# Softmax weights read where TensorE leaves them, and attention's head sums and weighings in groups of four steps

**Profile.** One profiled execution on the slowest core, in us unless ns is written; L12 is line 12 of the kernel. 1 busy time (PEld: TensorE's weight loads), 2 busy tenths in 40 slices (PEclk: granted clock), 3 DMA queues, 4 the chain that ended last, 5 costly groups with the idle time before them and its releaser, 6 DMA issues. The chain is left out here.

```text
span 4663.2 us, 67721 instructions
## 1 busy us (share of the span) xinstructions
PE 3656.5 (78%) x17983; PEld 2819.7 (60%) x17984; DVE 2830.8 (61%) x7798; ACT 1935.3 (42%) x5274; POOL 2370.6 (51%) x2470
## 2 busy tenths in 40 slices
PE   8577877877778799989989994777777777766693
PEld 4355655655556589979974443555555555545593
DVE  5378888888888855511112213777777777785456
ACT  2254444544445333323323334555555555436231
POOL 5456666766676434500012215666666666636441
PEclk9788888888888899989989996777777767775796
DMA  6546666666666431111114445444444444424346
GB/s 212 184 136 180 175 179 180 177 174 180 173 183 174 116 128 40 35 55 37 36 52 174 182 169 167 146 141 143 141 145 146 146 144 146 144 71 165 114 133 208
DMA packets 266461, 656.43 MB, mean 141 GB/s; under 512 B 52764, under 2 KB 140984, under 8 KB 250408
## 3 DMA queue, kind: packets, MB, share of 16 engines
q0 software_dynamic: 128768, 394.47, 29.5%
q1 hardware_dynamic: 130328, 251.92, 15.5%
q10 hardware_dynamic: 7056, 6.43, 0.4%
HBM read 521.34 MB, written 131.29 MB: 140 GB/s over the span
## 5 line engine op out<-in xcount | busy, mean ns | idle before, releaser
L278 POOL DMA_INDIRECT attn_KV<-kv_tab,attn_stage x880 | 942.1, 1071 | 468.9 <-issue 239.5
L1844 POOL DMA_INDIRECT rel_V<-h_tab,rel_stage x880 | 874.0, 993 | 480.1 <-issue 238.5
L1947 PE MATMUL rel_SP<-rel_V,rel_OH 128*128 128x264 f32 x1760 | 679.3, 525 | 40.9 <-issue 30.2
L379 PE MATMUL attn_QP<-node,attn_OHT 128*128 x1760 | 557.0, 446 | 45.4 <-issue 32.1
L391 PE MATMUL attn_SP<-attn_KV 128*128 128x264 f32 x1760 | 502.9, 412 | 52.3 <-issue 29.3
L2014 DVE TENSOR_TENSOR node<-node,rel_SP 128x264 f32 x880 | 368.6, 419 | 287.7 <-DMA gate_X<-in_x 172.6
L1947 PEld LDWEIGHTS rel_SP<-rel_V,rel_OH 128*128 128x128 f32 x1760 | 408.4, 257 | 168.3 <-issue 75.5
L391 PEld LDWEIGHTS attn_SP<-attn_KV 128*128 128x128 f32 x1760 | 350.5, 204 | 131.6 <-issue 69.6
L379 PEld LDWEIGHTS attn_QP<-node,attn_OHT 128*128 128x128 f32 x1760 | 361.0, 220 | 103.2 <-issue 51.9
L454 DVE TENSOR_TENSOR attn_KV<-attn_KV,attn_QP 128x512 f32<-128x512 f32 x440 | 298.2, 678 | 78.3 <-DMA kv_tab<-qkv_KV 32.3
L1740 PE MATMUL pr_H<-WX,pr_YT 128*128 128x512 f32 x784 | 345.5, 594 | 0.0
(11 more groups left out here) (393 smaller groups left out, 6637.3 us busy)
## 6 DMA issues: line engine op xcount, KB each, us to landing
rel_OHT<-dst_rows SPq DMA_DIRECT2D x55, 1024.0 KB
h_tab<-pr_H SPq DMA_DIRECT2D x49, 1056.0 KB
attn_KV<-kv_tab,attn_stage POOLq DMA_INDIRECT x880
rel_V<-h_tab,rel_stage POOLq DMA_INDIRECT x880
pair_Y<-y SPq DMA_DIRECT2D x105, 130.0 KB, 2.1
kv_tab<-qkv_KV SPq DMA_DIRECT2D x49, 256.0 KB
mix_Y<-y_out SPq DMA_DIRECT2D x49, 256.0 KB, 4.1
attn_runs<-runs SPq DMA_DIRECT2D x55, 192.0 KB
```

What stands on the lines that cost most here:

```text
L278: pool.indirect_dma_start(out=KV[:, i * IT + u, 0:2 * FEAT], out_offset=None, in_=d["kv_tab"][:, :], in_offset=bass.IndirectOffsetOnAxis(a ...
L379: mm = pe.matmul(QP[(2 * i + v) % BANKS][:, (u % 2) * FEAT:(u % 2 + 1) * FEAT], OHT[:, u, :], query(blks[v]), start=True, stop=True)
L1844: pool.indirect_dma_start(out=V[:, i * IT + u, :], out_offset=None, in_=d["h_tab"][:, :], in_offset=bass.IndirectOffsetOnAxis(ap=stage[:, ...
L1947: pe.matmul(SP[(c * IT + u) % SUMS][:, 0:NUMC], OH[:, j * IT + u, :], V[:, j * IT + u, :], start=True, stop=True).then_inc(s["sums"], 1)
```

**Timings so far.**

| | before |
|---|---|
| median of 3 executions | 4665.77 us (4663.81 to 4675.84) |
| profiled execution, its own time | 4664.99 us |
| its span in the trace | 4663.2 us |
| busy over the span: PE, VectorE, ScalarE, GpSimd | 78%, 61%, 42%, 51% |
| attention, 1000 to 1600 us: PE, VectorE, ScalarE, GpSimd busy | 471.53, 511.10, 289.96, 398.82 of 600 us |
| relational, 3000 to 3600 us: PE, VectorE, ScalarE, GpSimd busy | 434.14, 433.37, 310.04, 404.12 of 600 us |

**Reference program.**

```python
# attention layer: nodes n, edges src -> dst
attn = jnp.einsum('ehd,ehd->eh', k[src], q[dst]) + attn_bias
a = jnp.exp(attn - segment_max(attn, dst)[dst])
a = a / segment_sum(a, dst)[dst]
out = segment_sum(v[src] * a[:, :, None], dst).reshape(n, FEAT) @ Wo.T
# relational layer
h_src, h_dst = h_all[edge_type, src], h_all[edge_type, dst]
scores = leaky(einsum('ehd,hd->eh', h_src, attn_src) + einsum('ehd,hd->eh', h_dst, attn_dst))
w = jnp.exp(scores - jnp.maximum(segment_max(scores, dst), 0.0)[dst])
w = w / (segment_sum(w, dst) + 1e-12)[dst]
out = segment_sum(h_src * w[..., None], dst)
```

**Modification.**

- Attention's head sums (`sum_heads`) and weighings (`weigh`) work on quads of four steps, in one VectorE operation each, at half as many places.
- In both edge stages the weighing reads the weights from PSUM, in a bank of their own (WB), instead of from ScalarE's copy. The copy is still made, since its columns are summed into the denominators, and the first weighing of a group still waits for it.
- PSUM has eight banks: attention's query banks go from three to two, the relational stage's sum banks from five to four.
- The semaphores `weighted` and `reduced` of attention count quads; TensorE's transpose of the next weights waits for the last weighing of the weights before.

```diff
--- before.py
+++ after.py
@@ -196,11 +196,10 @@
     PERIODS = G + 2
     RING = 3
     QUADS = IT // 4
-    BANKS = 3
-    LEAD = 3
+    BANKS = 2
     SUMS = 2
     ROW = 2 * FEAT + HEADS
-    assert BANKS == RING and PAIRS % BANKS == 2
+    assert PAIRS % BANKS == 0
     with ExitStack() as ctx:
         s = sems(nc, m, "attn", "staged far masks turned turned_sb q_rows product reduced st_turned biased scan rows row_sums rows_l "
                  "cols most neg exp w_turned w_copied rows_f fac_in fac_out fac_less factor rescaled rescale weighted moved sums added "
@@ -231,7 +230,9 @@
         QP = [ctx.enter_context(nc.psum_tensor(f"attn_QP{i}", [P, 2 * FEAT], F32)) for i in range(BANKS)]
         CH = ctx.enter_context(nc.psum_tensor("attn_CH", [P, 512], F32))
         SP = [ctx.enter_context(nc.psum_tensor(f"attn_SP{i}", [P, 512], F32)) for i in range(SUMS)]
-        T, W = CH[:, 0:P], CH[:, P:2 * P]
+        WB = ctx.enter_context(nc.psum_tensor("attn_WB", [P, 512], F32))
+        T, W = CH[:, 0:P], WB[:, 0:P]
+        weights = W.rearrange("p (h s) -> p s h", s=IT)
         row_f, row_l = CH[0:1, 2 * P:3 * P], CH[0:1, 3 * P:4 * P]
         col_f, col_l, pfac = CH[:, P:P + 1], CH[:, P + 1:P + 2], CH[:, 2 * P:2 * P + HEADS]
         query = lambda blk: m.node[:, bass.ds(blk * NUMC + NUMC, FEAT)]
@@ -297,7 +298,7 @@
                 def move_masks(k, i, q):
                     if has(k, G):
 
-                        act.wait_ge(s["reduced"], k * PAIRS + (2 * q + 2))
+                        act.wait_ge(s["reduced"], k * QUADS + (q + 1))
                         act.copy(KV[:, i * IT + 4 * q:i * IT + 4 * q + 4, 0:P], OHB[:, 4 * q:4 * q + 4, :]).then_inc(s["moved"], 1)
 
                 def distances(k, q):
@@ -376,14 +377,14 @@
 
                         need(pe, s["product"], k * PAIRS + (v + 1 - BANKS))
                         for u in (2 * v, 2 * v + 1):
-                            mm = pe.matmul(QP[(2 * i + v) % BANKS][:, (u % 2) * FEAT:(u % 2 + 1) * FEAT], OHT[:, u, :], query(blks[v]),
+                            mm = pe.matmul(QP[v % BANKS][:, (u % 2) * FEAT:(u % 2 + 1) * FEAT], OHT[:, u, :], query(blks[v]),
                                            start=True, stop=True)
                         mm.then_inc(s["q_rows"], 1)
 
                 def sum_pair(c, j, v):
                     if has(c, G):
-                        pe.wait_ge(s["weighted"], c * PAIRS + (v + 1))
                         if v % 2 == 0:
+                            pe.wait_ge(s["weighted"], c * QUADS + (v // 2 + 1))
                             pe.wait_ge(s["moved"], c * QUADS + (v // 2 + 1))
 
                         need(pe, s["added"], c * PAIRS + (v + 1 - SUMS))
@@ -398,7 +399,7 @@
                     to = blocks_of(k, mybir.EngineType.PE) if has(k, G) else None
                     dst_rows(k, i, to, 0)
                     if has(g, G):
-                        pe.wait_ge(s["reduced"], (g + 1) * PAIRS)
+                        pe.wait_ge(s["reduced"], (g + 1) * QUADS)
 
                         need(pe, s["rescaled"], g)
                         pe.transpose(T, ST[:, :], m.ident[:, :]).then_inc(s["st_turned"], 1)
@@ -430,6 +431,8 @@
                     if has(g, G):
                         pe.wait_ge(s["rows_f"], 3 * g + 3)
                         pe.wait_ge(s["exp"], g + 1)
+
+                        need(pe, s["weighted"], g * QUADS)
                         pe.transpose(W, EX[:, :], m.ident[:, :]).then_inc(s["w_turned"], 1)
                     turn_masks(k + 1, 1)
                     sum_pair(c, n, 7)
@@ -451,24 +454,24 @@
                             dve.wait_ge(kv_in[i][v // 2], (turn + 1) * (16 * 4))
                         dve.wait_ge(s["q_rows"], k * PAIRS + (v + 1))
                         keys = KV[:, i * IT + 2 * v:i * IT + 2 * v + 2, 0:FEAT]
-                        dve.tensor_tensor(keys, keys, QP[(2 * i + v) % BANKS][:, :].rearrange("p (s c) -> p s c", c=FEAT),
+                        dve.tensor_tensor(keys, keys, QP[v % BANKS][:, :].rearrange("p (s c) -> p s c", c=FEAT),
                                           ALU.mult).then_inc(s["product"], 1)
 
-                def sum_heads(k, i, v):
+                def sum_heads(k, i, q):
                     if has(k, G):
-                        dve.wait_ge(s["product"], k * PAIRS + (v + 1))
-                        if v == 0:
+                        dve.wait_ge(s["product"], k * PAIRS + (2 * q + 2))
+                        if q == 0:
 
                             need(dve, s["st_turned"], k)
-                        dve.tensor_reduce(ST[:, :].rearrange("p (h s) -> p s h", s=IT)[:, 2 * v:2 * v + 2, :],
-                                          KV[:, i * IT + 2 * v:i * IT + 2 * v + 2, 0:FEAT].rearrange("p s (a b) -> p s a b", b=DH),
+                        dve.tensor_reduce(ST[:, :].rearrange("p (h s) -> p s h", s=IT)[:, 4 * q:4 * q + 4, :],
+                                          KV[:, i * IT + 4 * q:i * IT + 4 * q + 4, 0:FEAT].rearrange("p s (a b) -> p s a b", b=DH),
                                           AX.X, ALU.add).then_inc(s["reduced"], 1)
 
-                def weigh(c, j, v):
-                    if has(c, G) and v < PAIRS:
-                        at = j * IT + 2 * v
-                        rows = KV[:, at:at + 2, FEAT:2 * FEAT].rearrange("p s (a b) -> p s a b", b=DH)
-                        dve.tensor_tensor(rows, rows, KV[:, at:at + 2, 2 * FEAT:ROW].unsqueeze(3).to_broadcast([P, 2, HEADS, DH]),
+                def weigh(c, j, q):
+                    if has(c, G):
+                        at = j * IT + 4 * q
+                        rows = KV[:, at:at + 4, FEAT:2 * FEAT].rearrange("p s (a b) -> p s a b", b=DH)
+                        dve.tensor_tensor(rows, rows, weights[:, 4 * q:4 * q + 4, :].unsqueeze(3).to_broadcast([P, 4, HEADS, DH]),
                                           ALU.mult).then_inc(s["weighted"], 1)
 
                 def rescale(c, blks):
@@ -570,16 +573,14 @@
                             factor(g)
                         if v == 1:
                             scan_back(g, j)
-                        if v < PAIRS - LEAD:
-                            weigh(c, n, v + LEAD)
+                        if v in (0, 2, 4):
+                            weigh(c, n, v // 2 + 1)
                         if v == 7 and has(g, G):
                             dve.wait_ge(s["w_copied"], g + 1)
                             weigh(g, j, 0)
-                        sum_heads(k, i, v)
+                        if v % 2:
+                            sum_heads(k, i, v // 2)
                         add(c, blks, v)
-                        if v == 7:
-                            weigh(g, j, 1)
-                            weigh(g, j, 2)
 
                 every_period(dve, body, PERIODS)
                 dve.wait_ge(s["added"], G * PAIRS)
@@ -1755,7 +1756,7 @@
     PERIODS = G + 2
     RING = 3
     QUADS = IT // 4
-    SUMS = 5
+    SUMS = 4
     LEAD = 3
     with ExitStack() as ctx:
         s = sems(nc, m, "rel", "rel_of staged far masks near dst_masks q_rows q_used reduced scored sg_turned scan rows row_sums rows_l "
@@ -1788,7 +1789,9 @@
         QP = [ctx.enter_context(nc.psum_tensor(f"rel_QP{i}", [P, 8 * RH], F32)) for i in range(2)]
         CH = ctx.enter_context(nc.psum_tensor("rel_CH", [P, 512], F32))
         SP = [ctx.enter_context(nc.psum_tensor(f"rel_SP{i}", [P, 512], F32)) for i in range(SUMS)]
-        T, W = CH[:, 0:P], CH[:, P:2 * P]
+        WB = ctx.enter_context(nc.psum_tensor("rel_WB", [P, 512], F32))
+        T, W = CH[:, 0:P], WB[:, 0:P]
+        weights = W.rearrange("p (h s) -> p s h", s=IT)
         row_f, row_l = CH[0:1, 2 * P:3 * P], CH[0:1, 3 * P:4 * P]
         col_f, col_l, pfac = CH[:, P:P + 1], CH[:, P + 1:P + 2], CH[:, 2 * P:2 * P + HEADS]
         steps_heads = lambda a: a.rearrange("p (s h) -> p s h", h=HEADS)
@@ -1977,6 +1980,8 @@
                     if has(g, G):
                         pe.wait_ge(s["rows_f"], 3 * g + 3)
                         pe.wait_ge(s["exp"], g + 1)
+
+                        need(pe, s["weighted"], g * PAIRS)
                         pe.transpose(W, EX[:, :], m.ident[:, :]).then_inc(s["w_turned"], 1)
                     sum_pair(c, n, 6)
                     if has(g, G):
@@ -2017,7 +2022,7 @@
                     if has(c, G) and v < PAIRS:
                         at = j * IT + 2 * v
                         rows = V[:, at:at + 2, 0:FEAT].rearrange("p s (a b) -> p s a b", b=DH)
-                        dve.tensor_tensor(rows, rows, V[:, at:at + 2, FEAT:NUMC].unsqueeze(3).to_broadcast([P, 2, HEADS, DH]),
+                        dve.tensor_tensor(rows, rows, weights[:, 2 * v:2 * v + 2, :].unsqueeze(3).to_broadcast([P, 2, HEADS, DH]),
                                           ALU.mult).then_inc(s["weighted"], 1)
 
                 def rescale(c, blks):
```

**After the run.** New time over old: 1.0165, so slower.

The changed kernel took 4747.62 us in the median (4739.98 to 4757.28), beside 4668.83 us for the kernel before in the same comparison: 1.0165 times as long, with a 95% interval of 1.0152 to 1.0177, 79 us more. The profiled execution took 4739.97 us, its span is 4738.2 us.

The account below looks back on a forecast made before the run. The prediction took VectorE to set the pace in attention, so time leaving it leaves the period. Its terms, 31 + 8 - 4 - 5 = 30 us less, gave 4636 us, between 4598 and 4672.

Parts of the forecast that it names:

- that the weights come from PSUM gives nothing by itself: Attention's weighings: reading weights from PSUM saves 0 us, since product (reads PSUM) and weighing (doesn't) both took 677 ns.
- The saving by merging: VectorE in attention: 8 of 16 operations go per period, each merge saving nearer 70 ns; 0.55 us a period, 31 us.
- 8 us from fewer unnamed waits of the additions: Attention's additions on VectorE: fewer instructions may trim waits the trace cannot name, 111.0 us in 1000; 8 us saved.
- 4 us for the lost query bank: Attention: two query banks instead of three bind PE closer to VectorE; product waited only 15.7 us in 1000; 4 us charged.
- 5 us for the relational stage: Relational stage: no operation gained, a sum bank lost; additions already waited 62.1 us for PE's sums; 5 us charged.
- The rival: Both stages: PE needs the lost banks, VectorE's waits grow some 60 us against 31 saved, 4695 us; slower given 0.14.

**Why the prediction was wrong.**

It forecast 4636 us, 30 us less than before, by a sum over VectorE's own time. The kernel took 79 us more.

- **The step that failed: "that the weights come from PSUM gives nothing by itself".** It compared VectorE's durations alone, and those held (674 ns in a kernel that weighs two steps from PSUM, 677 from SBUF). But a weighing with two SBUF inputs also held back GpSimd's gathers, and from PSUM it no longer does: a gather's issue went from 1071 to 948 ns. With the gathers closer together, late signals of TensorE fall on ScalarE's copies at the end of a period, and TensorE, which needs ScalarE before it can transpose the next scores, waits for it 122.7 us in 1000 instead of 24.4. Attention's period grows from 25.2 to 26.7 us, 1.4 us in each of 55 periods, the 76 us of the stage. **This is the main cause.** With that one operand put back to SBUF and all else as changed, the kernel took 4624.34 us, 0.9961 of before (0.9947 to 0.9975), and TensorE's wait was 1.5 us. With the operand left in PSUM and each gather delayed to 1.40 us after the last one by a useless fill on GpSimd, it took 0.999 (0.998 to 1.0001), with a wait of 21.8 us; a fill too small to change the spacing left 1.0129, with 132.0 us.
- **The saving by merging, 31 us of VectorE time: real, but sized too high and buried.** VectorE's busy time fell by 0.3 us a period where 0.55 was forecast. With the operand put back it fell by 0.4 us (838.88 us in 40.4 periods, against 840.10 in 39.6 before), and the rest of the change gave 19 us (4643.54 to 4624.34).
- **8 us from fewer unnamed waits of the additions: wrong.** What the trace calls remote fell from 111.0 to 65.1 us in 1000, but the waits put down to TensorE's sums rose from 29.9 to 107.4. An addition waits for no engine but TensorE, so these are two names for one wait, and their sum rose. In the kernel before it was nearly all lateness of the signal: 133.6 of 142.1 us lie behind the recorded end of the sum, and after the change 126.9 of 174.2. Fewer VectorE instructions took next to nothing from that part.
- **4 us for the lost query bank, 5 us for the relational stage: harmless, as charged or less.** Two banks alone gave 0.9991 (0.9982 to 1.0001), and the relational stage kept its length (1311.9 and 1309.7 us).
- **The rival, that for want of the lost PSUM banks VectorE waits longer for TensorE, up to 4695 us, had the direction but not the cause.** VectorE did wait longer for TensorE, but two banks alone cost nothing.
- The thing to read was in the profile of before: gathers of 0.95 us as a rule whose mean was 1071 ns. What stretched some of them was VectorE's weighing, and taking the operand out of SBUF let them go.

What stays open is how close gathers delay TensorE's signals. In the periods shown the waits end as the gathers drain, and spacing the gathers moves or ends the waits, but the trace does not show through what. No run spaced the gathers of a kernel that reads the weights from SBUF, so it is not shown that spacing gains only what the operand's move had lost. TensorE's granted clock does not explain the loss, being 0.87 between 400 and 1400 us before and after. With the operand put back it was 0.95 and with the gathers 1.40 us apart 0.91; two query banks alone had 0.91 as well and took as long as the kernel before, so there the clock alone bought nothing.

**What to carry to other kernels.**

An operand's place can matter to an engine that doesn't read it: before moving one between SBUF and PSUM, look at what overlaps the instruction on GpSimd, not only at its own duration. It need not matter: in the relational stage the same move shortened the gathers, too (993 to 957 ns), and its length stayed (1311.9 and 1309.7 us). A wait that nobody designed can pace the transfers, and an engine set free by a change will issue sooner, so ask what that collides with. When a change with several parts goes wrong, put back one operand at a time; here two theories on the larger parts fell before the smallest part showed itself.

**What the runs showed of the hardware.**

- Gathers that start while VectorE weighs with two SBUF inputs are held back: 155 of 167 took over 1.05 us, where 0.95 is usual. With one of the inputs in PSUM none of 113 did. The weighings themselves lost nothing (678 ns when they started during a gather, 676 otherwise).
- TensorE's signals can come long after its matmuls' recorded ends: 5.2 us in one period of the changed kernel, where the sum ends at 923.53 us and the addition starts at 928.72, and 5.0 us in one of the kernel before (916.49 and 921.44). The additions' waits, in 1000 us with the weights in PSUM, were 174.2 us with gathers 1.25 us apart, 135.1 at 1.40 and 4.7 at 1.62; at 1.62 the products waited 184.5 us instead of 24.3.
- Slower issue can be faster: with the weights in PSUM, 387 ns of fill after every gather cost 0.28% against before, no fill at all 1.65%.
- A fill of 0.12 us after each gather changed their spacing by nothing (1.26 us), as it ran in the 0.30 us between them; a fill of 0.17 us that GpSimd waits for made it 1.40 us.
